# A long convolution and a four-layer FFN: first tiles grown chunk by chunk, filters made on VectorE, w3's first four tiles in turns

### What does this kernel compute?

```python
fx = rfft(xt, n=pad); ff = rfft(filt[::-1], n=pad)            # filter of 2048 taps along the sequence
conv = irfft(fx * ff, n=pad)[:, :, L - 1:L - 1 + seq]
x = layernorm(x + conv)                                       # x: (4, 4096, 1024) fp32
tlin = lambda x, w, s: einsum('bsi,oi->bso', x, w) * s        # w ternary (-1, 0, 1)
h = silu(tlin(x, w1_w, w1_s)) * tlin(x, w2_w, w2_s)           # 1024 -> 4096
h = gelu(tlin(h, h1_w, h1_s)); h = gelu(tlin(h, h2_w, h2_s))  # 4096 -> 4096, twice
x = layernorm(x + tlin(h, w3_w, w3_s))                        # 4096 -> 1024
```

### What does the change do?

The first four tiles of P are no longer made as pairs: for each of the first twelve chunks, whole (E is the even chunk, O the odd one), TensorE adds one of 9 taps to each of up to four open tiles, in four PSUM buffers, and ScalarE copies them out (p_tile). Six more pairs of high and remainder buffers (xE) hold the even chunks; they lie over tiles 4 to 7 of P. Pairs 0 and 1 fall away; pairs 2 and 3 run side by side, 4 and 5 stay interleaved, and 6 to 11 run one by one (products O, B, A of one, then the next). The filter arrives in three pieces, each between two chunks; the sums of taps (fsums), and the two later filters that GpSimd made, are made by VectorE; the identity matrix is loaded from ScalarE's queue. VectorE's finish is cut into take (PSUM read) and norm, and these are placed anew among the preparation of chunks; the order of output tiles (TORDER) follows. In w3, the first four token tiles of the first half take turns: each piece of weights is used for all four before the next piece.

```diff
+ND = 6
+FPIECES = ((0, 2), (2, 5), (5, NTAP))
...
-TORDER = (1, 0, 3, 2, 5, 7, 4, 6, 9, 11, 8, 10, 13, 15, 12, 14)
+TORDER = (1, 0, 3, 2, 5, 4, 7, 6, 9, 8, 11, 10, 13, 12, 15, 14)
...
-    split = [(k, j - (k == "B")) for j in range(NJ) for k in "OBA" if k != "B" or j not in (0, NJP)]
+    split = []
+    for j in range(NJ):
+        split += [("E", j)] * (j < ND) + [("O", j)]
+        if 3 <= j < NJP or j > NJP:
+            split.append(("B", j - 1))
+        if j >= 2 and j not in (9, 10, 11):
+            split.append(("A", j))
+        if j == 11:
+            split += [("A", 9), ("A", 10), ("A", 11)]
...
         def room(M, kind):
 
-            if M >= 2:
-                if kind == "P":
-                    t.wait_ge(s_pev if M < 6 else s_yev, M - 1 if M < 6 else M - 5)
-                else:
-                    t.wait_ge(s_podd if M < 6 else s_yodd, M - 1 if M < 6 else M - 5)
+            if kind == "P":
+                t.wait_ge(s_pev if M < 6 else s_yev, (0, 0, 1, 3, 5, 6)[M] if M < 6 else M - 5)
+            elif M < 4:
+                t.wait_ge(s_pev, 2 * M - 2)
+            else:
+                t.wait_ge(s_podd if M < 6 else s_yodd, M - 3 if M < 6 else M - 5)
...
-        def grown(M):
-
-            for k in range(6):
-                if M == 0 and k == 1:
-                    t.wait_ge(s_fp, 2)
-                if k < 5:
-                    zp(M, k)
-                if 1 <= k:
-                    zp(M + 1, k - 1)
-                if 1 <= k < 5:
-                    zb(M, k - 1)
-                if 2 <= k:
-                    zb(M + 1, k - 2)
-            za(M)
-            za(M + 1)
-
-        t.wait_ge(s_fp, 1)
-        grown(0)
+
+        for c in range(2 * ND):
+            k, j = "EO"[c % 2], c // 2
+            t.wait_ge(s_lo, split_no[k, j])
+            h, l = xh[k][j], xl[k][j]
+            for n, (a, _) in enumerate(FPIECES):
+                if a == c:
+                    t.wait_ge(s_fp, n + 1)
+            for i in range(4):
+                f = c - i
+                if 0 <= f < NTAP:
+                    for g in range(2):
+                        o = slice(g * 512, (g + 1) * 512)
+                        t.matmul(pp[i][:, o], Fh[:, 0, f, :], h[:, o], start=f == 0, stop=False)
+                        t.matmul(pp[i][:, o], Fh[:, 0, f, :], l[:, o], start=False, stop=False)
+                        mm = t.matmul(pp[i][:, o], Fl[:, 0, f, :], h[:, o], start=False, stop=f == NTAP - 1)
+            mm.then_inc(s_pc, 1)
+        t.wait_ge(s_fg, 1)
         for M in (2, 3):
+            for k in range(5):
+                zp(M, k)
+        for M in (2, 3):
+            for k in range(4):
+                zb(M, k)
+        za(2)
+        za(3)
+        t.wait_ge(s_fq, 1)
+
+        for k in range(6):
+            if k < 5:
+                zp(4, k)
+            if 1 <= k:
+                zp(5, k - 1)
+            if 1 <= k < 5:
+                zb(4, k - 1)
+            if 2 <= k:
+                zb(5, k - 2)
+        za(4)
+        za(5)
+        for M in range(6, NM):
+            if M == 8:
+                t.wait_ge(s_fq, 2)
             for k in range(5):
                 zp(M, k)
             for k in range(4):
                 zb(M, k)
             za(M)
-        t.wait_ge(s_fq, 1)
-        grown(4)
-        for M in (6, 8, 10):
-            if M == 8:
-                t.wait_ge(s_fq, 2)
-            for i in (M, M + 1):
-                for k in range(5):
-                    zp(i, k)
-                for k in range(4):
-                    zb(i, k)
-            za(M)
-            za(M + 1)
...
+            early = [i for i in range(NOG) if i % NB < NB - 1]
+            for tl in range(4):
+                w3_room(tl, 0)
+            for c in range(8):
+                t.wait_ge(s_w3[c], 16 * (p + 1))
+                for tl in range(4):
+                    for ic in early:
+                        if ic // 4 == c:
+                            w3_mm(tl, 0, ic, ic == 0, False)
+            t.wait_ge(s_gelu, 4 * n + 4)
+            for tl in range(4):
+                w3_mm(tl, 0, NB - 1, False, False)
+                w3_mm(tl, 0, NOG - 1, False, True)
             for dh in range(2):
-                for tl in range(NTP):
-                    m = dh * NTP + tl
-                    va = (V11 if tl < 4 else V12, XT[p] if tl < 4 else V22)
-                    if dh == 1:
-                        t.wait_ge(s_y, p * 16 + tl + 1)
-                    elif tl == 0:
-                        t.wait_ge(s_comb, 5 * n)
-                    elif tl <= 2:
-                        t.wait_ge(s_copy, 2 * n + tl)
-                    else:
-                        t.wait_ge(s_comb, 5 * n + tl - 2)
-
-                    order = [i for i in range(NOG) if i % NB < NB - 1] + [NB - 1, NOG - 1]
-                    for i, ic in enumerate(order):
-                        if m == 0 and i == NOG - 2:
-                            t.wait_ge(s_gelu, 4 * n + 4)
-                        a, q = W3CELL[dh * 8 + ic // 4]
-                        if tl == 0 and (ic % 4 == 0):
-                            t.wait_ge(s_w3[dh * 8 + ic // 4], 16 * (p + 1))
-                        mm = t.matmul(bank(tl), R[:, va[ic // NB], ic % NB, (tl % 4) * 128:(tl % 4 + 1) * 128],
-                                      R[:, a, 4 * q + ic % 4, :], start=i == 0, stop=i == NOG - 1)
-                    mm.then_inc(s_pw3, 1)
+                for tl in range(4 if dh == 0 else 0, NTP):
+                    w3_room(tl, dh)
+                    for ic in range(NOG):
+                        if dh == 1 and tl == 0 and ic % 4 == 0:
+                            t.wait_ge(s_w3[8 + ic // 4], 16 * (p + 1))
+                        w3_mm(tl, dh, ic, ic == 0, ic == NOG - 1)
...
+
+        def fsums(f, src, fin):
+
+            v.drain()
+            v.tensor_add(Fq[:], src[:, 0:8:2, :], src[:, 1:9:2, :])
+            v.drain()
+            v.tensor_copy(Fh[:, f, NTAP:NFB, :], Fq[:])
+            v.drain()
+            v.tensor_sub(Fl[:, f, NTAP:NFB, :], Fq[:], Fh[:, f, NTAP:NFB, :]).then_inc(fin, 1)
+
+        def fprep_q(n):
+
+            src = Fst[:, :, n, :]
+            v.tensor_copy(Fh[:, 1 + n, 0:NTAP, :], src)
+            v.drain()
+            v.tensor_sub(Fl[:, 1 + n, 0:NTAP, :], src, Fh[:, 1 + n, 0:NTAP, :])
+            fsums(1 + n, src, s_fq)
 
         def ready(i):
             if i < 2 * NJP:
@@ -417,8 +478,11 @@
         def diffs(j):
 
             e, o = stg[2 * j % NSTG], stg[(2 * j + 1) % NSTG]
...
         def lo(k, j):
-            src = stg[(2 * j + (k != "A")) % NSTG]
+            src = stg[(2 * j + (k in "OB")) % NSTG]
+            dst = xl[k][j] if k == "E" else xl[k][j % RING]
             v.wait_ge(s_hi, split_no[k, j])
-            v.tensor_sub(xl[k][j % RING][:], src[:], xh[k][j % RING][:]).then_inc(s_lo, 1)
+            v.drain()
+            v.tensor_sub(dst[:, :], src[:], (xh[k][j] if k == "E" else xh[k][j % RING])[:, :]).then_inc(s_lo, 1)
 
         def prep(j, whole=True):
-            diffs(j)
-            lo("O", j)
-            if j not in (0, NJP):
-                v.drain()
-                lo("B", j - 1)
-            if whole:
-                v.drain()
-                lo("A", j)
+            if j < ND:
+                lo("E", j)
+                lo("O", j)
+            if j >= 2:
+                diffs(j)
+                if j >= ND:
+                    lo("O", j)
+                if ("B", j - 1) in split_no:
+                    lo("B", j - 1)
+                if whole:
+                    lo("A", j)
...
+        def take(n, M, odd):
+
             y1 = x1f[n % 3][:]
-            v.wait_ge(s_zb if odd else s_za, M + 1)
+            v.wait_ge(s_zb if odd else s_za, M - 1)
             if n >= 3:
                 v.wait_ge(s_x1fst[n % 3], 16 * (n // 3))
                 v.wait_ge(s_x1b, n - 2)
@@ -469,66 +545,62 @@
                 v.tensor_add(y1, pp[M % 2 * 2 + 1][:], snap[M % 2][:]).then_inc(s_yodd, 1)
             else:
                 if n == 1:
-                    v.wait_ge(s_pev, 4)
-                with_p(M, y1, pp[M % 2 * 2][:], ti).then_inc(s_yev, 1)
+                    v.wait_ge(s_pev, 6)
+                with_p(M, y1, pp[M % 2 * 2][:], 2 * (M - 4)).then_inc(s_yev, 1)
...
+        def norm(n):
+            y1 = x1f[n % 3][:]
             v.drain()
             stats(n, x1f[n % 3])
             v.wait_ge(s_rstd, n + 1)
             m = mv[n % 2]
             v.tensor_scalar(y1, y1, m[:, 0:1], m[:, 3:4], ALU.subtract, ALU.mult).then_inc(s_x1n, 1)
...
         v.memset(eps[:], 1e-5).then_inc(s_eps, 1)
-        fprep(0, 0, 2)
-        v.wait_ge(s_xld[1], 16)
+        fprep(0)
+        lo("E", 0)
         lo("O", 0)
-        diffs(0)
-        v.drain()
-        lo("A", 0)
-        fprep(1, 2, NTAP)
-        for j in range(1, 7):
+        fprep(1)
+        lo("E", 1)
+        fprep(2)
+        lo("O", 1)
+        prep(2)
+        prep(3)
+        fsums(0, Fp, s_fg)
+        for j in range(4, NJP):
```

(301 more changed lines are left out.)

6 lines of the change are left out of this document (removed).

### What did one profiled run look like?

The page is one execution under the profiler, slowest core; times in us unless marked ns, Lnnn a source line. Parts: engine busy times, 40 slices in busy tenths (PEclk is TensorE's granted clock), DMA queues, the critical chain, the costliest instruction groups (busy, mean ns, idle before and its releaser), DMA issues.

```text
span 2531.5 us, 30110 instructions; the slowest of 8 cores (2514.4 to 2531.5 us)
## 1 busy us (share of the span) xinstructions
PE 2474.4 (98%) x11248; PEld 1108.7 (44%) x11248; DVE 1195.5 (47%) x1874; ACT 433.3 (17%) x601; POOL 229.0 (9%) x394
## 2 busy tenths in 40 slices
PE   6999999999999999999989999999999999999988
PEld 2434444444444444444434444444444444444433
DVE  7577332345444574444415333354444754544414
ACT  3333211111111111111100111121111111111100
POOL 1310000000000000000110000000000000000200
PEclk8879999999999999999989999999999999999989
DMA  5785544455555555555594444455555555554671
GB/s 179 169 219 156 128 79 75 75 83 85 90 86 89 87 86 90 85 91 84 91 199 109 84 75 75 75 85 91 87 89 85 90 85 91 84 92 84 107 168 67
DMA packets 86542, 255.98 MB, mean 101 GB/s; under 512 B 24416, under 2 KB 24416, under 8 KB 86400
## 3 DMA queue, kind: packets, MB, share of 16 engines
q0 software_dynamic: 54496, 198.34, 46.5%
q1 hardware_dynamic: 31904, 55.71, 6.8%
HBM read 413.40 MB, written 20.97 MB: 172 GB/s over the span
## 4 chain that ended last, share of the span: by engine, by line
PE 91%; DMA 3%; DVE 2%; DVEq 2%; issue 1%; POOL 0%; POOLq 0%; ACT 0%; ACTq 0%; SPq 0%
PE pp L357 59%; PE pp L316 17%; PE pp L386 8%; DMA R<-w 2%; PE pp L226 2%; PE pp L227 2%; PE pp L228 2%; DVEq L439 1%; DMA stg<-x 1%; DVEq L427 0%; DVE xlB L433 0%; DVEq L424 0%; DMA eye_sb<-eye 0%; DVE ws L544 0%; DVE ws L543 0%
## 5 line engine op out<-in xcount | busy, mean ns | idle before, releaser
L357 PE MATMUL pp<-R,ws 128*128 128x512 bf16 x5120 | 1149.6, 380 | 6.7 <-DVE ws L544 6.7
L357 PEld LDWEIGHTS pp<-R,ws 128*128 128x128 bf16 x5120 | 501.4, 98 | 613.5 <-issue 11.7
L357 PE MATMUL pp<-R,wq 128*128 128x512 bf16 x2048 | 483.8, 379 | 0.0
L541 DVE TENSOR_TENSOR ws<-wq 128x512 bf16<-128x512 bf16 x256 | 108.4, 424 | 718.5 <-DMA wq<-h 394.1
L316 PE MATMUL pp<-Rx,wq 128*128 128x512 bf16 x2048 | 442.4, 379 | 0.0
L357 PEld LDWEIGHTS pp<-R,wq 128*128 128x128 bf16 x2048 | 200.4, 98 | 241.6
L316 PEld LDWEIGHTS pp<-Rx,wq 128*128 128x128 bf16 x2048 | 200.4, 98 | 241.6
L835 POOL DMA_DIRECT2D wq<-h x256 | 135.1, 528 | 1427.1 <-PE pp L357 1365.8
L386 PE MATMUL pp<-R 128*128 128x512 bf16 x1024 | 231.2, 388 | 16.3 <-DMA R<-w 16.3
L590 DVE SCALAR_TENSOR_TENSOR R<-pp,scl_sb,tb 128x1024 bf16<-128x1024 f32 x64 | 82.2, 1284 | 296.9 <-PE pp L316 290.4
L748 ACT ACTIVATE tb<-pp 128x512 f32<-128x512 f32 x64 | 38.3, 598 | 1057.5 <-PE pp L357 1057.5
(11 more groups left out here) (84 smaller groups left out, 1268.1 us busy)
## 6 DMA issues: line engine op xcount, KB each, us to landing
wq<-h POOLq DMA_DIRECT2D x256, 512.0 KB, 5.7
wq<-w POOLq DMA_DIRECT2D x64, 512.0 KB, 5.3
stg<-x SPq DMA_DIRECT2D x40, 512.0 KB, 6.6
R<-w POOLq DMA_DIRECT2D x32, 512.0 KB, 28.4
stg<-x POOLq DMA_DIRECT2D x24, 512.0 KB, 8.9
x1f<-x1f SPq DMA_DIRECT2D x16, 512.0 KB, 3.0
Rf<-x1f SPq DMA_DIRECT2D x16, 512.0 KB, 24.5
out<-Rf SPq DMA_DIRECT2D x16, 512.0 KB, 2.6
```

The costliest lines, as they stand in the source:

```text
L357: mm = t.matmul(bank(7 * rr + j), w[:, b * 128:(b + 1) * 128], R[:, a, 4 * q + b, :], start=q == 0 and b == 0, stop=q == 3 and b == 3)
L541: v.tensor_add(e[:, 0:512], quad(0, 1), quad(3, 4))
```

### What were the times without the change?

| what | value |
|---|---|
| time, 3 runs | 2526.6 us (2525.97 to 2526.78) |
| the profiled execution's own time | 2533.07 us |
| its span (slowest core) | 2531.5 us; the eight cores 2514.4 to 2531.5 |
| mean granted TensorE clock, cores 0 to 7 | 0.978, 0.981, 0.991, 0.984, 0.990, 0.990, 0.990, 0.989 |
| busy share, slowest core | PE 98%, DVE 47%, ACT 17%, POOL 9% |
| chain that ended last | PE 91%, DMA 3%, DVE 2%, DVE's queue 2%, issue 1% |
| granted clock in the first five of 40 slices | 8, 8, 7, 9, 9 tenths (9 is 90% or more) |
| PE waits before the convolution's first products, core 0 | 25.3 us in 5 waits, on the remainders xlO of VectorE; 0.9 us on snap |
| PE busy in the 40 us from 160 to 200 us, core 0 | 36.45 us at granted clock 0.82; 1.00 in the 60 us after |
| first FFN matmul of the chain, core 0 | 277.6 us |

### Faster or slower?

The edit saved 1.2% of the run time.

Taken side by side, the kernel before took 2526.69 us (median of 4 runs, 2525.97 to 2529.28) and the changed kernel 2496.51 us (median of 4 runs, 2494.67 to 2497.45). The ratio is 0.9878, with a 95% interval of 0.9861 to 0.9895: faster by 1.2%. The profiled execution of the changed kernel took 2497.45 us, and its slowest core spanned 2495.9 us; the eight cores lie between 2488.4 and 2495.9 us, with mean granted clocks of 0.993 to 0.995. Here and in the experiments, executions in which one or both dies showed a lower granted clock are left out, and medians are over the others.

The account below looks back on a forecast made before the run. The prediction took TensorE to bound nearly the whole kernel, with the change acting where it starves. It summed 2526.6 - 22 (w3) - 9 (convolution) = 2496 us, between 2483 and 2513.

Parts of the forecast that it names:

- -22 us in w3: Start of w3: with four tiles in turns the waits for weights nearly vanish, bringing -22 us.
- -9 us in the convolution: Convolution: less early TensorE idle, set against added matmuls, filter work and new waits, summed to -9 us.
- the matmuls missing in the stretch (60): First 40 us of w3: 127 matmuls where full clock gives 187; the 60 missing are 12.8 us in each pass.
- some of the w3 gain would be lost in the second half: Second half of w3: a little waiting left, as it now starts sooner after its weights; no separate size given.
- 28 us of idle time on a full-clock core: Convolution: TensorE idle for 11.8, 7.1 and 9.1 us in three stretches, while VectorE and chunk loads set the pace.
- 10.3 us for 48 more matmuls: Convolution: 216 matmuls for 168, costing 10.3 us at 214 ns each.
- 3 us before TensorE gets the remainder (xlO) of chunk pair 12: Convolution: new wait, estimated at 3 us, as chunk 12's remainder buffer comes free only after the late A splits.
- up to 9 us before the snap of pair 6: Convolution: new wait of up to 9 us, the snap being queued behind four normalizations.
- The filter work moved onto VectorE: Convolution: some 8 us of filter work moved onto VectorE, counted against the gain.
- The early idle: Convolution: most of TensorE's early idle goes, as whole chunks give it 24 matmuls a chunk without differences.
- core 0, at granted clock 0.81, would gain less: Convolution: core 0 runs at clock 0.81, 228 matmuls in 60 us for 280, and gains less.
- The way to a slower time: Convolution and w3: 0.81 clock lasts, VectorE delays every pair, w3's pieces come too late; about 2535 us, slower 0.06.

### Why was the prediction right?

The prediction was 2496 us, from -22 us in w3 and -9 us in the convolution; measured were 2496.5 us, and -23.5 and -7.9 us with either half put in alone.

**The main cause is the turns in w3.** They alone took the kernel from 2528.7 to 2505.1 us, 23.5 of the 31.4 us that the two halves bring when each runs alone. Before, the first token tile of w3 was 32 matmuls, 6.8 us of work at full clock, and it needed eight 512 KB pieces of weights of which the last ended a wait 16.6 us after w3's first matmul (1277.3 to 1293.9 us on core 0). From 1281 us on a piece let at most four matmuls run, 0.86 us of work, and the next ended a wait some 3 us later. TensorE stood idle for 8.2 us there in each pass, in five short gaps, and ran at a granted clock of 0.70 in the first 20 us. It did 128 matmuls in 40 us, where 186 fit. Four tiles in turns give 128 matmuls, 27 us of work (the prediction wrote 29), to the same eight pieces, 3.4 us to each; no wait remains on any core, the granted clock stays at 1.00, and 186 matmuls run in the 40 us. The idle time is only two thirds of it: 16.3 us of waits on the slowest core, but 58 matmuls, 12.4 us at 214 ns, lost in each pass. The rest is the low clock after and between the gaps. The prediction's way, to count the matmuls missing in the stretch (60) and not the idle time, gave the right size. With only two tiles in turns, 1.7 us of work to a piece, waits of 1.9 to 7.0 us by core stayed, where one tile had 10.3 to 16.3, so it is the work that each piece unlocks that counts.

**That some of the w3 gain would be lost in the second half, which starts sooner after its weights, did not come true.** There is no wait for w3's weights anywhere in the kernel after.

**The convolution was right in sum, less so in its parts.** The terms named were 28 us of idle time on a full-clock core, less 10.3 us for 48 more matmuls, 3 us before TensorE gets the remainder (xlO) of chunk pair 12 and up to 9 us before the snap of pair 6, VectorE's copy of that pair's first products, on which its A products wait. With the last term at its full 9 they add up to 6 us, not to the 9 that were written, so the sum came out at the measured 7.9 partly by luck. The filter work moved onto VectorE, put at 8 us without a row, took 9.1 us on core 3 for the two later filters. The early idle went, as said: core 7's TensorE idles 0.3 us from 12 to 100 us, where it idled 18.9. The new waits came where they were expected and somewhat longer: 3.0 to 7.2 us on the remainder and 9.9 to 13.6 us on snaps, by core, in place of 3 and 9. On core 7 the waits after the start fell by 16.2 us, the added matmuls cost 10.3, and the convolution ended 8.6 us sooner (270.7 to 262.1); the waits and matmuls explain 5.9 of these, and the other 2.7 us are not assigned.

**Why the snap comes late was only half seen.** It was put down to four normalizations ahead of it in VectorE's queue. With the snap taken before the last two of them, and before a chunk pair's preparation, the wait moved from pair 6 to pair 7 (from 11.1 us to 9.6 us on core 3, to 6.2 or 6.3 us on cores 4 to 7), and the kernel gained only 1 to 4 us (4 to 6 us against the kernel before beside it). With the second loads of six chunks cut short, so that VectorE waits less for them, the earlier wait halved (4.5 to 2.2 us in the mean), the snap's wait grew by as much, and the time stayed (2494.2 against 2494.1 us). So neither the order at pair 6 nor those loads alone hold it. VectorE takes its work in one order, with some 34 us of it and of small waits between 130 and 165 us on core 3, and what one step gains the next waits for. Which of them binds, the output buffers among them, stays open; a fourth output buffer was not tried.

**The forecast that core 0, at granted clock 0.81, would gain less was not put to the test.** Its convolution ended 12.0 us sooner, more than any core's but core 1, the other one with 0.81; but in the kernel after no core showed 0.81 there, so the 12.0 us mix the change with the clock. The higher clock is not a merit of the change: with the old convolution and w3's turns, another execution showed 0.97 to 1.00 between 40 and 100 us on the four cores of that die, and with the new convolution and the old w3 cores 0 and 1 showed 0.90 between 12 and 40 us. The size of the gain does not rest on it: where the two halves were measured apart, the executions of the kernel before that were counted had mean granted clocks of 0.984 to 0.990 on every core.

**The way to a slower time** was that the low clock would last through the convolution and that w3's pieces would come too late. Neither showed in the kernel after: no core had 0.81, and none waited for w3's weights.

### What carries over to other kernels?

When a stage begins while its weights are still landing, compare the work that one arriving piece unlocks with the time between pieces. Where it is less, keep several accumulators open and spend each piece on all of them; here four tiles of 32 matmuls covered the landing that one tile could not, and two left 1.9 to 7.0 us of waits. Price such a gap by the matmuls that the stretch holds at full clock less those it held, since the idle time misses what the clock loses.

A gain at the head of a pipeline is worth what the engine that feeds the next steps lets through. Before moving one step forward in an engine's order, look whether the step after it is already full.

### What did the runs show of the hardware?

The cost of a gap is longer than the gap. In the kernel before, w3's first 20 us on core 0 held 37 matmuls at a granted clock of 0.70 and 8.2 us of idle time; the other 11.8 us at 214 ns would have held 55. The two levels of the clock are seen matmul by matmul at the start of the kernel after (timeline of core 0: start, us, instruction):

```profile
11.55 0.58 PE L290 MATMUL pp<-xE,Fh 128*128 128x512 bf16 x1 [11.55 <-DVE xE L499]
...
12.79 0.63 PE L290 MATMUL pp<-xE,Fh 128*128 128x512 bf16 x1
13.22 0.63 PE L291 MATMUL pp<-xE,Fh 128*128 128x512 bf16 x1
...
16.98 0.38 PE L291 MATMUL pp<-xlO,Fh 128*128 128x512 bf16 x1
17.19 0.38 PE L292 MATMUL pp<-xhO,Fl 128*128 128x512 bf16 x1
```

After the idle start the matmuls begin about 0.43 us apart (1.2 GHz), and later 0.21 us apart (2.4 GHz). The Trainium skill, "TensorE: Matmul & The Clock Gate", section "Wait — 56ns, not 53.3ns?", gives 426.7 and 215.7 ns between starts for matmuls of 512 columns at the two levels. The trace agrees with both: 0.43 us here, and 214 ns where full clock gave 280 matmuls in 60 us.

A granted clock of 0.81, neither of those two levels, stood on cores 0 and 1 of the kernel before over 40 to 160 us, with 228 matmuls in 60 us where full clock gave 280 elsewhere. The Trainium skill, "TensorE: Matmul & The Clock Gate", section "Seeing it yourself", describes a state of 13/16 that a peak-current limit sets for a whole die. The level agrees, the extent does not: cores 2 and 3 of that die showed 1.00 in 40 to 100 us at the same time, and all eight cores ran the FFN's dense matmuls, whose weights are ternary, at 1.00 from 300 to 1260 us. With the new convolution and the old w3, the means between 12 and 40 us were 0.90 on cores 0 and 1, 1.00 on 2 and 3, 0.97 on 4 and 5, and 0.93 on 6 and 7, so neighbours had the same. What sets the level here stays open.

Of two neighbouring cores (0 and 1, 2 and 3, 4 and 5, 6 and 7), the one that began to load w3's weights first had them sooner. With two tiles in turns, cores 0, 2, 4 and 7 began 1.4 to 3.5 us before their neighbours in the first pass (each time counted from the core's own first instruction). A piece took 25.1 to 25.8 us there from issue to landing, in the median of 16, and 27.7 to 28.2 us on the neighbours; over both passes the first waited 1.9 to 3.8 us, the others 6.6 to 7.0. The kernel before shows the same in its first pass: 25.0 to 26.0 us on cores 1, 2, 4 and 6, which began first, and 28.0 to 28.4 us on the others, though core 1 was only 0.7 us ahead of core 0. I had not expected so small a lead to matter; why it does was not tested.
